# Masking the last heads of a convolution from PSUM, and the order of three steps at the seam of two stages (one core)

## The chip, the cores and the metric

One core of a Trainium2 chip. The metric is the time of one execution on the device in microseconds; lower is better. The time before is the median of three runs.

## The reference, cut to what matters

```
def reference(x, length, slot, log_dt, C, log_A_real, A_imag, D, W, b, lora_As, lora_Bs):
    # x: (32, 64, 1024) fp32: batch, heads, positions
    K = 2 * real(einsum('hn,hnl->hl', Ct, exp(P)))        # a kernel of 1024 lags for each head, 64 modes
    y = causal convolution of x with K, per head, + x * D
    y = y * (arange(1024)[None, :] < length[:, None])     # mask by position and batch element
    x = x + y                                             # called x1 below
    A, Bm = lora_As[slot], lora_Bs[slot]                  # (1024, 16), (16, 1024) for each batch element
    return x + x @ W.T + b + 2 * (x @ A) @ Bm
```

## The kernel before, in words

Stage one is the convolution. The 1024 positions are 8 blocks of 128 and the 64 heads 8 groups of 8. TensorE multiplies each head's inputs with a Toeplitz block of the first 128 lags and with powers of the modes, applied to states that VectorE carries from block to block (`scan`). The outputs of group 2 and later are made by `outputs(g)`, four steps r of two heads each, in turn in two banks of `psY`; ScalarE copies each step into `x` with `take_y(g, r)`, and the product of a step waits until the bank of two steps before is copied (`y_taken`). The last group, 7, is made by `last_local` and `last_states` in `psU`, a bank for each two heads, so it waits for no copy; `y_ready` counts finished steps, `y_taken` copied ones (it starts at 2).

Stage two is the matrix product in 16 tiles of two batch elements (128 rows: 2 x 64 heads). For each tile VectorE makes x1 = xt + x * mask (`make_x1`, for the first tile `x1_early`), ScalarE rounds it to fp32r (`xs_hi`, `split_x`), VectorE subtracts for the rest (`xs_lo`, `low_x`). TensorE's `tile(t, u)` adds up three products: xs_hi with w_hi (L592), xs_lo with w_hi (L597), xs_hi with w_lo (L606), sixteen instructions each, and behind each half of the last one a product of the stacked h and the stacked B (L610), which brings LoRA and the bias. `lora_h` (L579), the product of x1 with A for two tiles at once, stands in each even tile between the two halves of L597 and waits for the x1 of the tile after (`x1_ready`). VectorE then sums it into `h_stk` (`stack_h`), and stacks B's high and low parts in `b_stk` (`stack_b`). Tiles alternate between `psU[:, 0:4]` and `psU[:, 4:8]`, the banks of heads 0 to 3 and 4 to 7 of group 7.

The weights are split in stage one: VectorE adds the identity to a slice of W (`eye_w`), ScalarE rounds it (`split_w(g)`, L680), VectorE subtracts (`low_w(g)`, L901). `split_w(0)` also waits for `bias_ready`, as the bias parts that VectorE adds in L1117 lie in the memory of that slice of `w_hi`.

Every engine has one queue, written out by hand, in which a waiting instruction holds all behind it. Around the seam they are: TensorE: `outputs(4)`, `(5)`, `(6)`, `last_local(7)`, `last_states(7)`, tiles. ScalarE: L776 to L792, then `gather_a` (A of the first tiles), `split_first` for the first 56 heads (`EARLY`), the four `take_y(7, r)`, the conversion of the other 8 heads (L830), then a loop over tiles. VectorE: `low_w`, the first 56 heads of x1, the last 8 (both in `x1_early`, L1133 and L1136; `taken` is the count of copies that it waits for), `low_x`, `stack_b`, `make_x1` for tile 1, `stack_h`, then the loop. SP issues the loads: for tile t + 2 the rows of A and B, once `a_ready` and `b_ready` of tile t have come, and `xt` behind `h_ready` and `xs_lo_ready`; the stores of tile t stand behind those. POOL does nothing here.

`stack_b` for tile 0 has in front of it only the load of B and a credit that is given at the start. L533 holds products without a reader, of a constant with itself, at the start of the kernel.

Of the kernel before, what the change touches and what calls it, by code (L numbers as in the profile page):

```python
# [25 lines left out]
ALU = mybir.AluOpType  # L26
ACT = mybir.ActivationFunctionType
# [4 lines left out]
P = 128  # L32
B, H, L = 32, 64, 1024
N = 64
Q = 128
ND = L // Q
G = 8
NG = H // G
# [3 lines left out]

WARM = 18
WARM_GAP = 3
PI = 3.141592653589793
TWO_PI = 6.2831850
ROUND = 12582912.0
# [9 lines left out]
C_J, C_EYE, C_M2, C_OFF, C_OFFX, C_LPOS, C_EXP, C_BM, C_SEL, C_FIRST, C_END = (  # L57
    0, 129, 257, 321, 322, 323, 331, 355, 483, 485, 486)
# [23 lines left out]
def conv_then_lora(nc, xT, xB, par, dvec, lens, slots, wT, bias2, loraA, loraB, consts, out):  # L82
# [5 lines left out]
    with ExitStack() as ctx:  # L88
        def sb(name, shape, dt=F32, stack=ctx):
            return stack.enter_context(nc.sbuf_tensor(name, shape, dt))  # L90

        def sem(name):
            return ctx.enter_context(nc.semaphore(name))
# [36 lines left out]
        cst = sb("cst", [P, C_END])  # L130
        slot_ids = sb("slot_ids", [1, B], I32)
        credit = sb("credit", [1, 8])
        mask = sb("mask", [P, ND, B])
# [32 lines left out]
        xt = [sb("xt0", [P, ND, 2, H], stack=two), None]  # L166
# [9 lines left out]
        zt = sb("zt", [P, ND, 2, H], stack=two)  # L176
        xs_hi, xs_lo = [], []
# [6 lines left out]
        psU = ctx.enter_context(nc.psum_tensor("psU", [P, G, 256], F32))  # L184
        psY = ctx.enter_context(nc.psum_tensor("psY", [P, 2, 512], F32))
        psV = ctx.enter_context(nc.psum_tensor("psV", [P, 2, 512], F32))
# [35 lines left out]
        krow_ready = sem("krow_ready")  # L222
# [4 lines left out]
        y_ready = sem("y_ready")  # L227
        y_taken = sem("y_taken")
# [13 lines left out]
        x1_first = sem("x1_first")  # L242
        first_hi = sem("first_hi")
        first_masked = sem("first_masked")
        xs_hi_ready = sem("xs_hi_ready")
# [30 lines left out]
        def y_done(g):  # L276
            return y_at[g, G // 2 - 1] + 1
# [5 lines left out]
        HS = CG + 4  # L283

        EARLY = H - G
        YQ = G // 2

        def k_bank(q):
# [131 lines left out]
        def _(pe):  # L420
# [89 lines left out]

            def outputs(g, part=range(YQ)):
                for r in part:

                    at = y_at[g, r]
                    pe.wait_ge(y_taken, at + 1)
                    for k in range(2):
                        c = 2 * r + k
                        if c == 0:
                            pe.wait_ge(toep_ready[g % 2], (g // 2) * 16)
                        pe.matmul(psY[:, at % 2, k * 256:(k + 1) * 256], toep[g % 2][:, c, :], x[:, g * G + c, :],  # L520
                                  start=True, stop=False)
                        if c == 0:

                            pe.wait_ge(scan_step, STEPS * (UNIT_OF[g] + 1))
                        mm = pe.matmul(psY[:, at % 2, k * 256 + B:(k + 1) * 256], pows[PB[g]][:, c, 1:NJ],  # L525
                                       states(g)[:, c, :, :].rearrange("p d b -> p (d b)"), start=False, stop=True)
                    mm.then_inc(y_ready, 1)
# [8 lines left out]
            make_k_direct(0, 2)  # L536
            for _ in range(WARM_GAP):
                pe.matmul(psY[:, 1, 0:256], cst[:, C_EYE:C_EYE + P], cst[:, 0:256], start=True, stop=True)
# [17 lines left out]
            make_v(6, 6)  # L556
            outputs(3, range(3, YQ))
            inject(6)
# [4 lines left out]
            make_k(7, 7)  # L563
            for r in range(1, YQ):
                direct(1, r)
# [4 lines left out]
            last_states(7)  # L570


            pe.wait_ge(bias_ready, 2)
            pe.wait_ge(ones_made, 2)

# [44 lines left out]
        def _(act):  # L620
# [55 lines left out]
            def split_w(g):  # L676
                act.wait_ge(w_eye, g + 1)
                if g == 0:
                    act.wait_ge(bias_ready, 1)
                act.activation(w_hi[:, g, :], w_raw[:, g, :], ACT.Copy).then_inc(w_hi_ready, 1)  # L680

            def take_y(g, r):

                act.wait_ge(y_ready, y_at[g, r] + 1)
                y = psY[:, y_at[g, r] % 2, :].rearrange("p (a f) -> p a f", a=2)
                if g == NG - 1:
                    y = psU[:, 2 * r:2 * r + 2, :]
                act.activation(x[:, g * G + 2 * r:g * G + 2 * r + 2, :], y, ACT.Copy).then_inc(y_taken, 1)  # L688
# [85 lines left out]
            take_y(1, 3)  # L774
            for r in range(YQ):
                take_y(4, r)  # L776
            take_y(5, 0)
            take_y(5, 1)
            split_w(0)
            take_y(5, 2)  # L780
            split_w(1)
            take_y(5, 3)
            split_w(4)
# [18 lines left out]
            def gather_a(t, u, i):  # L802
                act.wait_ge(in_a[u], i * 32 + 32)
                act.activation(a_f[u][:].rearrange("p c (k r) -> p c k r", k=2),
                               a_raw[u][:].rearrange("p k (c r) -> p c k r", r=R), ACT.Copy).then_inc(a_ready, 1)
# [17 lines left out]

            gather_a(0, 0, 0)
            split_first(slice(0, EARLY), 1)
            for r in range(YQ):
                take_y(NG - 1, r)
            act.wait_ge(first_hi, 1)
            act.wait_ge(x1_first, 2)
            act.activation(xs_hi[0][:].rearrange("p d (b h) -> p d b h", b=2)[:, :, :, EARLY:H],  # L830
                           xt[0][:, :, :, EARLY:H], ACT.Copy).then_inc(xs_hi_ready, 1)
            with act.Fori(0, NT // 2 - 1) as i:
                for u in range(2):
                    t = i * 2 + u
# [10 lines left out]
        def _(dve):  # L845
# [12 lines left out]
            def col(k, n=1):  # L858
                return tmp[:, k * H:(k + n) * H]
# [100 lines left out]
            dve.wait_ge(rates_ready, 2)  # L960
            mark(dve.tensor_scalar(col(20), theta, TURN / (2 * PI), None, ALU.mult))
            raw = mark(dve.tensor_scalar(col(21), theta, TURN / (2 * PI), ROUND * TURN, ALU.mult, ALU.add))
            dve.tensor_scalar(freq[:], theta, 1.0 / (2 * PI), None, ALU.mult).then_inc(freq_ready, 1)
            dve.wait_ge(dve_step, raw)
# [163 lines left out]
            def x1_early(rows, n, taken):  # L1128

                dve.wait_ge(y_taken, taken)  # L1130
                z = x[:].rearrange("p h (d b) -> p d b h", b=B)[:, :, 0:2, rows]
                m = mask[:, :, 0:2].unsqueeze(3).to_broadcast([P, ND, 2, rows.stop - rows.start])
                dve.tensor_tensor(zt[:, :, :, rows], z, m, ALU.mult).then_inc(first_masked, 1)  # L1133
                dve.wait_ge(in_xt[0], 16)
                dve.wait_ge(first_masked, n)
                dve.tensor_tensor(xt[0][:, :, :, rows], xt[0][:, :, :, rows], zt[:, :, :, rows],  # L1136
                                  ALU.add).then_inc(x1_first, 1)

            def make_x1(t, u, i):

                z = x[:].rearrange("p h (d b) -> p d b h", b=B)[:, :, bass.ds(t * 2, 2), :]
                m = mask[:, :, bass.ds(t * 2, 2)].unsqueeze(3).to_broadcast([P, ND, 2, H])
                dve.tensor_tensor(zt[:], z, m, ALU.mult).then_inc(z_masked, 1)  # L1143
                dve.wait_ge(in_xt[u], i * 16 + 16)
                dve.wait_ge(z_masked, t)
                dve.tensor_tensor(xt[u][:].rearrange("p d b h -> p (d b h)"),  # L1146
                                  xt[u][:].rearrange("p d b h -> p (d b h)"),
                                  zt[:].rearrange("p d b h -> p (d b h)"), ALU.add).then_inc(x1_ready, 1)

            def low_x(t, u):  # L1150

                dve.wait_ge(xs_hi_ready, t + 1)
                dve.tensor_tensor(xs_lo[u][:].rearrange("p d f -> p (d f)"),  # L1153
                                  xt[u][:].rearrange("p d b h -> p (d b h)"),
                                  xs_hi[u][:].rearrange("p d f -> p (d f)").bitcast(F32),
                                  ALU.subtract).then_inc(xs_lo_ready, 1)

            def stack_b(t, u, i):

                dve.wait_ge(in_b[u], i * 32 + 32)  # L1160
                dve.wait_ge(out_ready, t * 2 + 2)
                dve.tensor_copy(b_stk[u][0:32, :], b_raw[u][:]).then_inc(b_hi_ready, 1)
                dve.tensor_copy(b_stk[u][32:64, :], b_raw[u][:]).then_inc(b_hi_ready, 1)
                dve.wait_ge(b_hi_ready, t * 2 + 2)
                dve.tensor_tensor(b_stk[u][64:96, :], b_raw[u][:], b_stk[u][0:32, :].bitcast(F32),  # L1165
                                  ALU.subtract).then_inc(b_ready, 1)
# [17 lines left out]
                                  ALU.subtract).then_inc(h_step, 1)  # L1184

            x1_early(slice(0, EARLY), 1, 2 + (NG - 1) * YQ)
            x1_early(slice(EARLY, H), 2, 2 + NG * YQ)
            low_x(0, 0)
            stack_b(0, 0, 0)
            make_x1(1, 1, 0)  # L1190
            stack_h(0, 0)
            with dve.Fori(0, NT // 2 - 1) as i:
                for u in range(2):
# [71 lines left out]
```

## Time and profile before

| | |
|---|---|
| median of 3 runs | 342.23 us (342.21 to 342.51) |
| the profiled execution's own time | 342.31 us |
| span in the profile | 340.5 us |
| granted TensorE clock, mean | 1.00 |
| TensorE, VectorE, ScalarE busy | 319.4, 265.1, 130.8 us |

The span runs from the first to the last instruction. Timeline rows give the start in us from the span's start, the duration (of all instructions of a merged row together), engine, line, operation, written tile <- read tiles, shape and count, and in brackets the idle time in front and what released the engine. TensorE's fp32 products are two instructions each, and a modelled end can lie behind the next start. Stage one ends at 137.4 us, tile 0 runs from 139.3 to 153.7 us, the last product ends at 337.4 us.

### The profile page before, as it was taken

How to read it: one execution, taken by the hardware profiler on the slowest of the kernel's cores; microseconds unless marked ns; L12 is line 12 of the kernel's file. 1: busy time of each engine (PE TensorE's matmuls, PEld its weight loads, DVE VectorE, ACT ScalarE, POOL GpSimd, SP SyncE). 2: the span in 40 equal slices, each digit the busy share in tenths (PEclk: the TensorE clock that was granted, in tenths of full speed). 3: DMA queues.
4: the chain of work that ended last, by engine and by line, in shares of the span. 5: the costliest groups of instructions: out<-in, count | busy, mean ns of one | idle time of the engine just before them, and what ended most of it. 6: DMA issues, size and time to landing. Idle time of an engine off the chain costs nothing.

```text
span 340.5 us, 5471 instructions
## 1 busy us (share of the span) xinstructions
PE 319.4 (94%) x1866; PEld 269.2 (79%) x1866; DVE 265.1 (78%) x439; ACT 130.8 (38%) x237; POOL 4.6 (1%) x18
## 2 busy tenths in 40 slices
PE   0698999999999989789999999999999999999996
PEld 0586999999999979668878788787788788788784
DVE  6998799799999987789579489399399399398440
ACT  5989758955333367212311311211211231132011
POOL 0400000000000000000000000000000000000000
PEclk9999999999999999999999999999999999999999
DMA  7901996049826544034233223232333323323011
GB/s 233 418 20 21 346 301 206 0 124 404 280 82 229 171 147 117 0 94 154 77 108 123 82 103 123 92 122 93 100 121 113 114 91 108 123 88 119 10 62 62
DMA packets 23595, 45.81 MB, mean 135 GB/s; under 512 B 2764, under 2 KB 13468, under 8 KB 22174
## 3 DMA queue, kind: packets, MB, share of 16 engines
q1 hardware_dynamic: 23362, 45.37, 39.7%
q10 hardware_dynamic: 220, 0.28, 0.2%
q8 instruction: 7, 0.11, 0.1%
q14 instruction: 6, 0.05, 0.0%
HBM read 37.15 MB, written 8.50 MB: 134 GB/s over the span
## 4 chain that ended last, share of the span: by engine, by line
PE 79%; DVE 15%; ACT 2%; issue 2%; DMA 1%; DVEq 0%; ACTq 0%
PE psU L606 18%; PE psU L597 17%; PE psU L592 16%; PE psY L490 7%; PE psU L447 5%; PE psY L520 3%; PE psV L433 3%; PE psY L525 3%; PE psY L579 2%; PE psU L610 2%; DVE st L927 1%; DVE sx L925 1%; DVE sa L922 1%; DVE sx L924 1%; DVE st L930 1%
## 5 line engine op out<-in xcount | busy, mean ns | idle before, releaser
L812 ACT ACTIVATE res<-psU 128x512 f32<-128x512 f32 x32 | 19.2, 599 | 136.1 <-PE psU L610 136.1
L606 PE MATMUL psU<-w_lo,xs_hi 128*128 128x512 f32 x256 | 64.9, 395 | 0.0
L597 PE MATMUL psU<-w_hi,xs_lo 128*128 128x512 f32 x256 | 64.4, 398 | 0.0
L592 PE MATMUL psU<-w_hi,xs_hi 128*128 128x512 f32 x256 | 62.4, 395 | 2.0 <-ACT xs_hi L830 2.0
L592 PEld LDWEIGHTS psU<-w_hi,xs_hi 128*128 128x128 f32 x256 | 47.9, 187 | 14.0 <-issue 2.3
L606 PEld LDWEIGHTS psU<-w_lo,xs_hi 128*128 128x128 f32 x256 | 48.1, 188 | 11.7
L597 PEld LDWEIGHTS psU<-w_hi,xs_lo 128*128 128x128 f32 x256 | 47.3, 187 | 12.6 <-issue 1.6
L490 PEld LDWEIGHTS psY<-x,window 128*128 128x128 f32 x256 | 36.4, 191 | 1.6 <-issue 0.8
L490 PE MATMUL psY<-x,window 128*128 128x256 f32 (+7 forms) x256 | 37.7, 307 | 0.0
L1174 DVE COPY h_sum<-psY 32x128 f32<-32x128 f32 x16 | 4.5, 279 | 38.2 <-PE psY L579 38.0
L1143 DVE TENSOR_TENSOR zt<-x,mask 128x1024 f32 (+1 forms) x15 | 30.0, 2003 | 0.5
L688 ACT ACTIVATE x<-psY 128x512 f32<-128x512 f32 x28 | 16.6, 592 | 25.5 <-PE psY L490 14.3
L626 ACT ACTIVATE turn<-cst,tmp 128x128 int32<-128x128 f32 x64 | 25.6, 482 | 1.5 <-ACT krow L667 1.2
L520 PE MATMUL psY<-x,toep 128*128 128x256 f32 x80 | 24.1, 383 | 1.3 <-ACT x L688 1.3
L799 ACT ACTIVATE xs_hi<-xt 128x1024 fp32r<-128x1024 f32 x15 | 15.9, 1059 | 23.1 <-DVE xt L1146 22.5
L525 PE MATMUL psY<-st,pows 128*128 128x224 f32 x80 | 21.7, 352 | 0.0
L533 PE MATMUL psV<-cst 128*128 128x256 f32 x36 | 10.1, 451 | 11.8 <-DVE modes L973 11.8
L1153 DVE TENSOR_TENSOR xs_lo<-xt,xs_hi 128x1024 fp32r<-128x1024 f32 x16 | 19.6, 1226 | 1.4 <-ACT xs_hi L830 0.4
L447 PE MATMUL psU<-x,vin 128*128 128x224 f32 x96 | 19.5, 356 | 0.8 <-issue 0.6
L1165 DVE TENSOR_TENSOR b_stk<-b_raw,b_stk 32x1024 fp32r<-32x1024 f32 x16 | 19.5, 1217 | 0.6
L1146 DVE TENSOR_TENSOR xt<-xt,zt 128x1024 f32<-128x1024 f32 x15 | 18.4, 1226 | 1.6
L533 PEld LDWEIGHTS psV<-cst 128*128 128x128 f32 x36 | 8.3, 233 | 13.2 <-issue 11.7
(140 smaller groups left out, 377.6 us busy)
## 6 DMA issues: line engine op xcount, KB each, us to landing
x<-xT SPq DMA_DIRECT2D x8, 1024.0 KB, 9.5
window<-kdir SPq DMA_DIRECT2D x16, 512.0 KB, 5.6
xt<-xB SPq DMA_DIRECT2D x16, 512.0 KB, 3.3
out<-res SPq DMA_DIRECT2D x32, 256.0 KB, 2.0
toep<-kpad SPq DMA_DIRECT2D x6, 512.0 KB, 8.3
w_raw<-wT SPq DMA_DIRECT2D x1, 2048.0 KB, 16.0
w_raw<-wT SPq DMA_DIRECT2D x2, 1024.0 KB, 4.7
a_raw<-loraA SPq DMA_DIRECT2D x32, 64.0 KB, 1.8
```

Source lines behind the costliest of these rows:

```text
L447: mm = pe.matmul(psU[:, c, 0:(ND - 1) * B], vin[:, c, :], x[:, q * G + c, 0:(ND - 1) * B], start=True, stop=True)
L490: mm = pe.matmul(psY[:, at % 2, k * 256 + lag * B:(k + 1) * 256], window[:, i % 4, lag * Q:lag * Q + Q], x[:, i, 0:(ND - lag) * B], start= ...
L520: pe.matmul(psY[:, at % 2, k * 256:(k + 1) * 256], toep[g % 2][:, c, :], x[:, g * G + c, :], start=True, stop=False)
L525: mm = pe.matmul(psY[:, at % 2, k * 256 + B:(k + 1) * 256], pows[PB[g]][:, c, 1:NJ], states(g)[:, c, :, :].rearrange("p d b -> p (d b)"), ...
L592: pe.matmul(acc[:, cols], xs_hi[u][:, c, :], w_hi[:, c, cols], start=(c == 0), stop=False)
L597: pe.matmul(acc[:, cols], xs_lo[u][:, c, :], w_hi[:, c, cols], start=False, stop=False)
L606: pe.matmul(acc[:, cols], xs_hi[u][:, c, :], w_lo[:, c, cols], start=False, stop=False)
L626: a = act.activation(turn[gen_at[q] % 3][:, c, :], cst[:, C_J + 1:C_J + NJ], ACT.Identity, bias=cst[:, C_OFF:C_OFF + 1], scale=rate[:, q * ...
L812: act.activation(res[u][:, 512 * half:512 * half + 512], psU[:, 4 * u + 2 * half:4 * u + 2 * half + 2, :].rearrange("p a f -> p (a f)"), A ...
L1143: dve.tensor_tensor(zt[:], z, m, ALU.mult).then_inc(z_masked, 1)
L1153: dve.tensor_tensor(xs_lo[u][:].rearrange("p d f -> p (d f)"), xt[u][:].rearrange("p d b h -> p (d b h)"), xs_hi[u][:].rearrange("p d f -> ...
L1165: dve.tensor_tensor(b_stk[u][64:96, :], b_raw[u][:], b_stk[u][0:32, :].bitcast(F32), ALU.subtract).then_inc(b_ready, 1)
```

## The change

Five edits. In TensorE's queue two products without a reader (`WARM_TILE`, written to `psV`) follow `last_states(7)`. In ScalarE's, `take_y(5, 2)` moves ahead of `split_w(0)`. The last 8 heads of the first tile are parted into 56 to 59, masked from `x` once their copies are there, and 60 to 63 (`LATE`), masked by VectorE straight from `psU` (`x1_last`, which waits for `y_ready`). ScalarE converts the two parts one by one, the last ahead of the copies (7, 2) and (7, 3), which only later tiles need. On VectorE `make_x1` for the second tile goes ahead of `stack_b` for the first and waits for all copies.

```diff
@@ -42,6 +42,7 @@
 
 WARM = 18
 WARM_GAP = 3
+WARM_TILE = 2
 PI = 3.141592653589793
 TWO_PI = 6.2831850
 ROUND = 12582912.0
@@ -283,6 +284,7 @@
         HS = CG + 4
 
         EARLY = H - G
+        LATE = H - 4
         YQ = G // 2
 
         def k_bank(q):
@@ -569,6 +571,10 @@
             last_local(7)
             last_states(7)
 
+
+            pe.wait_ge(krow_ready, NG * 3)
+            for _ in range(WARM_TILE):
+                pe.matmul(psV[:, 0, 0:256], cst[:, C_EYE:C_EYE + P], cst[:, 0:256], start=True, stop=True)
 
             pe.wait_ge(bias_ready, 2)
             pe.wait_ge(ones_made, 2)
@@ -776,8 +782,8 @@
                 take_y(4, r)
             take_y(5, 0)
             take_y(5, 1)
+            take_y(5, 2)
             split_w(0)
-            take_y(5, 2)
             split_w(1)
             take_y(5, 3)
             split_w(4)
@@ -823,12 +829,15 @@
 
             gather_a(0, 0, 0)
             split_first(slice(0, EARLY), 1)
-            for r in range(YQ):
+            for r in range(YQ - 2):
                 take_y(NG - 1, r)
-            act.wait_ge(first_hi, 1)
-            act.wait_ge(x1_first, 2)
-            act.activation(xs_hi[0][:].rearrange("p d (b h) -> p d b h", b=2)[:, :, :, EARLY:H],
-                           xt[0][:, :, :, EARLY:H], ACT.Copy).then_inc(xs_hi_ready, 1)
+            split_first(slice(EARLY, LATE), 2)
+            act.wait_ge(first_hi, 2)
+            act.wait_ge(x1_first, 3)
+            act.activation(xs_hi[0][:].rearrange("p d (b h) -> p d b h", b=2)[:, :, :, LATE:H],
+                           xt[0][:, :, :, LATE:H], ACT.Copy).then_inc(xs_hi_ready, 1)
+            take_y(NG - 1, YQ - 2)
+            take_y(NG - 1, YQ - 1)
             with act.Fori(0, NT // 2 - 1) as i:
                 for u in range(2):
                     t = i * 2 + u
@@ -1136,6 +1145,18 @@
                 dve.tensor_tensor(xt[0][:, :, :, rows], xt[0][:, :, :, rows], zt[:, :, :, rows],
                                   ALU.add).then_inc(x1_first, 1)
 
+            def x1_last():
+
+                dve.wait_ge(y_ready, y_done(NG - 1))
+                rows = slice(LATE, H)
+                n = H - LATE
+                z = psU[:, G - n:G, :].rearrange("p h (d b) -> p d b h", b=B)[:, :, 0:2, :]
+                m = mask[:, :, 0:2].unsqueeze(3).to_broadcast([P, ND, 2, n])
+                dve.tensor_tensor(zt[:, :, :, rows], z, m, ALU.mult).then_inc(first_masked, 1)
+                dve.wait_ge(first_masked, 3)
+                dve.tensor_tensor(xt[0][:, :, :, rows], xt[0][:, :, :, rows], zt[:, :, :, rows],
+                                  ALU.add).then_inc(x1_first, 1)
+
             def make_x1(t, u, i):
 
                 z = x[:].rearrange("p h (d b) -> p d b h", b=B)[:, :, bass.ds(t * 2, 2), :]
@@ -1184,10 +1205,12 @@
                                   ALU.subtract).then_inc(h_step, 1)
 
             x1_early(slice(0, EARLY), 1, 2 + (NG - 1) * YQ)
-            x1_early(slice(EARLY, H), 2, 2 + NG * YQ)
+            x1_early(slice(EARLY, LATE), 2, NG * YQ)
+            x1_last()
             low_x(0, 0)
+            dve.wait_ge(y_taken, 2 + NG * YQ)
+            make_x1(1, 1, 0)
             stack_b(0, 0, 0)
-            make_x1(1, 1, 0)
             stack_h(0, 0)
             with dve.Fori(0, NT // 2 - 1) as i:
                 for u in range(2):
```

## Rows read from the trace of the kernel before

**Rows 1.** Page: busy time, share of the span and instructions of each engine.

```profile
...
PE 319.4 (94%) x1866; PEld 269.2 (79%) x1866; DVE 265.1 (78%) x439; ACT 130.8 (38%) x237; POOL 4.6 (1%) x18
```

**Rows 2.** Timeline of TensorE around the seam: start, duration, instructions, idle before.

```profile
...
121.92 0.59 PE L520 MATMUL psY<-x,toep 128*128 128x256 f32 x2
...
124.14 0.70 PE L520 MATMUL psY<-x,toep 128*128 128x256 f32 x2 [1.25 <-ACT x L688]
...
130.72 3.62 PE L501 MATMUL psU<-x,toep 128*128 128x256 f32 x16
...
139.33 4.00 PE L592 MATMUL psU<-w_hi,xs_hi 128*128 128x512 f32 x16 [1.97 <-ACT xs_hi L830]
...
146.51 1.08 PE L579 MATMUL psY<-xt,a_f 128*32 128x128 f32 x32 [1.31 <-DVE xt L1146]
```

**Rows 3.** Chain of waits, in order of time: start, duration, engine, tile, line.

```profile
...
137.40 0.61 ACT x L688
...
153.85 3.74 PE psU L592 x16
...
165.53 3.74 PE psU L592 x16
...
178.40 3.73 PE psU L592 x16
```

**Rows 4.** Timeline of ScalarE around the seam.

```profile
...
122.55 1.06 ACT L680 ACTIVATE w_hi<-w_raw 128x1024 fp32r<-128x1024 f32 x1 [2.26 <-DVE w_raw L897]
123.51 0.58 ACT L688 ACTIVATE x<-psY 128x512 f32<-128x512 f32 x1
123.98 1.05 ACT L680 ACTIVATE w_hi<-w_raw 128x1024 fp32r<-128x1024 f32 x1
...
129.80 1.05 ACT L680 ACTIVATE w_hi<-w_raw 128x1024 fp32r<-128x1024 f32 x1
...
134.96 0.95 ACT L818 ACTIVATE xs_hi<-xt 128x896 fp32r<-128x896 f32 x1 [1.92 <-DVE xt L1136]
135.82 2.18 ACT L688 ACTIVATE x<-psU 128x512 f32<-128x512 f32 x4
138.89 0.31 ACT L830 ACTIVATE xs_hi<-xt 128x128 fp32r<-128x128 f32 x1 [0.89 <-DVE xt L1136]
```

**Rows 5.** Timeline of VectorE from the first tile's x1 on.

```profile
...
132.02 1.71 DVE L1133 TENSOR_TENSOR zt<-x,mask 128x896 f32<-128x896 f32 x1
133.84 1.09 DVE L1136 TENSOR_TENSOR xt<-xt,zt 128x896 f32<-128x896 f32 x1
138.03 0.37 DVE L1133 TENSOR_TENSOR zt<-x,mask 128x128 f32<-128x128 f32 x1 [3.10 <-ACT x L688]
138.50 0.29 DVE L1136 TENSOR_TENSOR xt<-xt,zt 128x128 f32<-128x128 f32 x1
...
140.37 0.68 DVE L1162 CAST b_stk<-b_raw 32x1024 fp32r<-32x1024 f32 x1
...
143.05 1.99 DVE L1143 TENSOR_TENSOR zt<-x,mask 128x1024 f32<-128x1024 f32 x1
145.14 1.23 DVE L1146 TENSOR_TENSOR xt<-xt,zt 128x1024 f32<-128x1024 f32 x1
147.21 0.28 DVE L1174 COPY h_sum<-psY 32x128 f32<-32x128 f32 x1 [0.85 <-PE psY L579]
...
149.32 0.28 DVE L1183 TENSOR_TENSOR h_stk<-h_f,h_stk 32x128 fp32r<-32x128 f32 x1
```

**Rows 6.** Line L533, the products without a reader: ns min/median/max.

```profile
...
L533 PE MATMUL psV<-cst x36: 379/379/765, 11.8 to 21.5; 128*128 128x256 f32 x36
```

**Rows 7.** Stretch between stages: busy time of each engine, granted clock, DMA.

```profile
...
137.40:139.30 1.90, 0.00 (x0) 0.00 (x0) 0.73 (x3) 1.01 (x3) 0.00 (x0) 1.00 0.00 0
```

**Rows 8.** Timeline of SP's issues: the load of x for tile 2.

```profile
...
147.36 0.33 SPq L376 DMA_DIRECT2D xt<-xB  x1
```

**Rows 9.** Tile xt: its loads, all sixteen, from issue to landing.

```profile
...
DMA to landing us min/median/max: 3.1/3.3/5.4
```
## The prediction

> **What bounds the kernel now.** I read the page first: TensorE is busy for 319.4 of 340.5 us [rows 1]. Nothing beside it is short of time, so only TensorE's gaps are worth anything, and only where the products behind them move up with them. TensorE's own timeline shows three gaps in the stretch that the change touches [rows 2]. At 124.14 it has stood for 1.25 us until ScalarE's copy of the outputs L688; at 139.33, the start of the first tile, for 1.97 us until the conversion L830; at 146.51, in the middle of that tile, for 1.31 us until VectorE's sum L1146. From 153.85 on the chain of waits is products alone, tile after tile [rows 3]: a microsecond won before that is won at the end. The rest of the work is to say what is late next at each gap.
>
> The time is made against the profiled execution: 342.31 us, span 340.5, so 1.81 lie around the span and stay. It is 0.08 above the median of 342.23, which I disregard beside the terms below.
>
> **Edit 1: the copy of (5, 2) goes ahead of the split of weight slice 0.** Today ScalarE stands from 120.29 to 122.55 in front of that split, which also waits for the bias sum, and only then takes (5, 2) at 123.51 [rows 4]. The outputs of group 6 need that copy for their buffer. Their products take (130.72 - 124.14 - 0.10) / 4 = 1.62 us a step, 0.10 being the slower restart (taken from the first pair after the wait, 0.70 against 0.59 shown for a usual pair) [rows 2]. The last half step of group 5 begins at 121.92, so TensorE is free at 121.92 + 0.81 = 122.73, and (5, 2) was ready about 1.4 us earlier, while ScalarE had nothing to do. The copy costs nothing and (6, 0) starts at 122.73.
>
> Late next is (6, 1), which needs the copy of (5, 3); that still stands behind two splits. ScalarE's starts are 0.96 apart from split to copy and 0.47 from copy to split [rows 4]. I leave the first split at 122.55: I don't see why it begins that late, so up to 0.4 us more could be won, and this end stays for the range. Then second split 123.50, copy 124.45, done 125.03 (copies last 0.58), TensorE 0.05 later as today: 125.08. A step and a restart later (6, 2) begins at 126.80; today it begins at 124.14 + 0.10 + 2 x 1.62 = 127.48. TensorE gains 0.67 and last_local begins at 130.05.
> ScalarE gains less. It is a chain of split, copy, split, copy by then: the last split starts at about 129.20 instead of 129.80 [rows 4]. The first mask multiply of VectorE starts 1.17 us behind that split's end, at 132.02 today [rows 4, 5], after one more weight subtraction. So it, its sum and the conversion of the first 56 heads (134.96 today) move by **0.60**, not 0.67.
>
> **Edit 2: the last four heads.** Today, after the last product of group 7: copy 137.40, multiply 138.03, sum 138.50, conversion 138.89, tile at 139.33 [rows 2 to 5]. Afterwards the copy leaves this chain, but a second small piece (heads 56 to 59) stands in it. The conversion starts at 134.36; copies (7, 0) and (7, 1) follow at 135.22 (0.86 behind, as 134.96 to 135.82) and 135.71 (four take 2.18 today, so about 0.5 each when none waits), and end at 136.30 [rows 4].
> Steps on 64 elements are not in the trace. Upper end for each: its time on 128 elements, 0.37, 0.29 and 0.31. Lower end: half of that, were there no fixed part. I take the straight line through the larger forms: multiply 1.71 for 896 against 0.37 for 128, sum 1.09 against 0.29, conversion 0.95 against 0.31 [rows 4, 5], so 64 elements less save 0.11, 0.07 and 0.05 (nearer to the upper end). The distances of start to start shrink from 0.47, 0.39 and 0.44 to 0.36, 0.32 and 0.39.
> VectorE: early multiply 136.33, sum 136.69, over at 136.91; last multiply 136.94. Group 7 is ready at 137.38 - 0.67 = 136.71 on TensorE, so that wait is already past: VectorE, not TensorE, is late. Last sum 137.30, conversion 137.62, tile at **138.01**. The conversion of heads 56 to 59 (137.01 to 137.3) ends before ScalarE is wanted again. With edit 1 undone the same chain gives 138.61. So edit 2 is worth 139.33 - 138.61 = **0.72**, edit 1 the 0.60. If no size were saved, these steps would cost some 0.45 more; if there were no fixed part, about 0.5 less.
> The last multiply reads PSUM in place of SBUF. The nearest rows: VectorE's copy of 32x128 out of PSUM takes 0.28 and its operation on 32x128 in SBUF 0.28 as well [rows 5]. I take no difference. Both read single elements far apart (heads lie 256 elements from each other), in PSUM as in SBUF. Upper end: as slow again, 0.26 more; below nothing I see no reason to go.
> The Trainium skill (VectorE: DVE Perf Modes, "The TRN2 errata") has a fixed part of 120 cycles for a PSUM source against 58 for SBUF at 0.96 GHz. That would be an estimate of 0.065 us more on this chain and 0.065 more in the time; the rows of equal 0.28 don't show it.
>
> The two products without a reader run on TensorE behind group 7, from 136.71. They are the form of L533, whose instructions take 0.379 each in the middle, two to a product [rows 6], with starts closer than that: over by about 137.7, 0.3 before the tile. Their price is nothing while that cover holds. They win nothing either: the granted clock is 1.00 in the gap of today [rows 7], and the restart's 0.10 comes from weights that can't be loaded before the conversion is done. The wait in front of them is for key rows that ScalarE copied ahead of group 4's outputs, in the same queue.
>
> The copies (7, 2), (7, 3) go behind the conversion, 137.8 to about 138.9. Queued behind them is only gather_a for the second tile. Who waits: VectorE's x1 of the second tile, which comes after low_x. Today what follows low_x begins 1.48 behind the conversion (138.89, 140.37) [rows 4, 5], so now 1.43 behind 137.62, at 139.05. Just in time, and a slip of up to 1.3 costs nothing (below).
>
> **Edit 3: x1 of the second tile ahead of stacking B.** Today VectorE stacks B from 140.37 to 143.05 and only then makes x1, over at 146.37 [rows 5]. Afterwards x1 runs 139.05 to 142.37 (3.32 as today). TensorE reaches the LoRA products behind sixteen L592 and eight L597, 3.74 + 1.87 + 0.10 for the restart [rows 3], at 143.72: no wait, 1.3 in hand. Tile 0 took 153.85 - 139.33 = 14.52; the undisturbed one takes 178.40 - 165.53 = 12.87, with the restart 12.97. Worth **1.55**, more than the 1.31 of idle, because the second restart goes too.
> Late next: stacking B 142.40 to 145.08, then stack_h 2.39 (147.21 to 149.60) [rows 5] to 147.5. TensorE wants both 2.34 before the tile's end (8 of L606 at 3.74 / 16 each and two stack products of the same length), at 150.98 - 2.34 = 148.64: 1.1 in hand. On SP the loads for tile 2 wait for the stacked B. x of tile 2 was issued at 147.36 [rows 8], 4.3 behind B, so now at 149.4 or before; with 3.3 us to land (5.4 at most) [rows 9] it is there at 152.7, VectorE's sum wants it at about 153.4. A late landing holds VectorE, then stack_h of tile 1, wanted at 150.98 + 11.68 - 2.34 = 160.3.
>
> **Sum.** 0.60 + 0.72 + 1.55 = 2.87; 342.31 - 2.87 = 339.44. I say 339.4.
>
> **Rivals.**
> A. The copy buys nothing (11%). For: 122.55 isn't explained, and two splits still stand before (5, 3). Against: 0.67 on TensorE follows from starts alone. 342.31 - 2.27 = 340.0.
> B. The stacks are late at the first tile (6%). For: 1.1 in hand only, and VectorE has no gap there. Against: all its durations are known. Up to all of edit 3 goes: 340.0 to 341.0, with a new wait of TensorE in front of the first L610.
> C. The two products run into the tile (3%). At the longest L533, 0.765 [rows 6], four take 3.06 from 136.71 to 139.77: the tile starts 1.76 late, 341.2. Against: TensorE comes straight from work at full clock.
> D. Slower: the load of tile 2 (6%). B stacked 2 us later than today delays the issue of x; with landing time T VectorE's sum starts at 149.4 + T and stack_h is over 3.66 later. TensorE waits from T = 7.2 on; from T = 10.1 the time is above today's, and at T = 11.5 it is 342.31 + 1.4 = 343.7. For: SP's queue is in order and its issue already takes 4.3. Against: 5.4 is the longest of sixteen. 4 of the 6% I give to slower by over 0.2%, 2 to less.
> The change might not do what it says at the last four heads: if reading PSUM gained nothing there, VectorE being late anyway, it is 342.31 - 2.15 = 340.2, which lies within the forecast's range.
>
> **Numbers.** The forecast has 74%. Its own range is 339.0 (0.4 from the earlier split; that and the sizes' lower end together are not likely) to 340.2 (0.45 for sizes, 0.26 for PSUM). With A and part of B the range is 338.9 to 340.7. About 0.2% (0.7 us) is what a measurement of this kernel can tell from none: every case but D is faster by more than that: 0.94; within 0.02; slower 0.04.
>
> **What would show it.** Right: no wait of TensorE at 122.7 but one of about 0.7 near 124.4, put down to L688; tile 0 at about 138.0 with a gap of about 0.3 behind the two products; LoRA products directly behind the eighth L597; tile 1 at about 151.0; 340.5 - 2.9 = 337.6 of span. Wrong: any wait before L610 or L606 of tiles 0 or 1, a tile start after 138.5, a mask multiply from PSUM above 0.4, the first multiply of 56 heads not before 131.6, or a granted clock under 1.00.

## The result, and the profile after

| | before | after |
|---|---|---|
| median | 342.37 us (6 runs, 342.21 to 342.52) | 339.86 us (6 runs, 339.13 to 340.06) |
| profiled execution: own time / span | 342.31 / 340.5 | 340.06 / 338.2 |
| ratio after : before, 95% interval | | 0.9922 (0.991 to 0.9933) |

The forecast was 339.4 in a range of 338.9 to 340.7. The total fits, but it is made of terms that came out differently and partly cancel: the edits brought 3.10 us at the seam, not 2.87, and 0.85 of that is lost again in the profiled execution, for a reason that lies 100 us ahead of the first edit.

The page of the kernel after:

```profile
span 338.2 us, 5482 instructions
...
PE 320.9 (95%) x1870; PEld 270.6 (80%) x1870; DVE 265.1 (78%) x441; ACT 131.1 (39%) x238; POOL 4.7 (1%) x18
```

TensorE around the seam, the same view as [rows 2] (line numbers have moved: L522 is the old L520, L598 the old L592, L585 the old L579, L577 the two new products):

```profile
...
123.57 0.59 PE L522 MATMUL psY<-x,toep 128*128 128x256 f32 x2
...
125.62 0.70 PE L522 MATMUL psY<-x,toep 128*128 128x256 f32 x2 [0.27 <-ACT x L694]
...
130.58 3.62 PE L503 MATMUL psU<-x,toep 128*128 128x256 f32 x16
134.04 3.19 PE L508 MATMUL psU<-st,pows 128*128 128x224 f32 x16
137.06 1.03 PE L577 MATMUL psV<-cst 128*128 128x256 f32 x4
138.47 4.00 PE L598 MATMUL psU<-w_hi,xs_hi 128*128 128x512 f32 x16 [0.38 <-ACT xs_hi L837]
...
144.27 1.08 PE L585 MATMUL psY<-xt,a_f 128*32 128x128 f32 x32
...
151.44 3.89 PE L598 MATMUL psU<-w_hi,xs_hi 128*128 128x512 f32 x16
```

Of the three waits one is left at 125.62, with 0.27 us, and one ahead of tile 0 at 138.47, with 0.38, where 1.97 stood. The two products without a reader fill part of that stretch: without them it is 1.24 (e5_no_products below). The wait ahead of L585 is gone: its row has no bracket. Tile 0 runs from 138.47 to 151.44, 12.97 us against 14.36 (139.33 to 153.69) before.

ScalarE, as in [rows 4] (L686 the splits, L694 the copies, L824 and L837 the conversions):

```profile
...
122.15 0.60 ACT L694 ACTIVATE x<-psY 128x512 f32<-128x512 f32 x1 [1.02 <-PE psY L527]
123.08 2.00 ACT L686 ACTIVATE w_hi<-w_raw 128x1024 fp32r<-128x1024 f32 x2 [0.33 <-DVE b_stk L1126]
124.99 0.58 ACT L694 ACTIVATE x<-psY 128x512 f32<-128x512 f32 x1
...
134.93 0.95 ACT L824 ACTIVATE xs_hi<-xt 128x896 fp32r<-128x896 f32 x1 [2.02 <-DVE xt L1145]
135.78 1.07 ACT L694 ACTIVATE x<-psU 128x512 f32<-128x512 f32 x2
137.51 0.26 ACT L824 ACTIVATE xs_hi<-xt 128x64 fp32r<-128x64 f32 x1 [0.66 <-DVE xt L1145]
138.08 0.26 ACT L837 ACTIVATE xs_hi<-xt 128x64 fp32r<-128x64 f32 x1 [0.32 <-DVE xt L1157]
138.25 1.07 ACT L694 ACTIVATE x<-psU 128x512 f32<-128x512 f32 x2
```

VectorE, as in [rows 5]; the first row is the last step of the scan, L1126 the bias sum, L1155 the multiply from PSUM:

```profile
...
121.05 0.69 DVE L939 TENSOR_TENSOR st<-st,sx 128x512 f32<-128x512 f32 x1
121.77 1.22 DVE L1126 TENSOR_TENSOR b_stk<-scratch 2x1024 fp32r<-2x1024 f32 x1
...
136.88 0.26 DVE L1142 TENSOR_TENSOR zt<-x,mask 128x64 f32<-128x64 f32 x1 [1.99 <-ACT x L694]
137.25 0.23 DVE L1145 TENSOR_TENSOR xt<-xt,zt 128x64 f32<-128x64 f32 x1
137.50 0.23 DVE L1155 TENSOR_TENSOR zt<-psU,mask 128x64 f32<-128x64 f32 x1
137.76 0.23 DVE L1157 TENSOR_TENSOR xt<-xt,zt 128x64 f32<-128x64 f32 x1
...
139.51 1.98 DVE L1164 TENSOR_TENSOR zt<-x,mask 128x1024 f32<-128x1024 f32 x1
141.59 1.23 DVE L1167 TENSOR_TENSOR xt<-xt,zt 128x1024 f32<-128x1024 f32 x1
...
144.16 1.22 DVE L1186 TENSOR_TENSOR b_stk<-b_raw,b_stk 32x1024 fp32r<-32x1024 f32 x1
...
147.52 0.28 DVE L1204 TENSOR_TENSOR h_stk<-h_f,h_stk 32x128 fp32r<-32x128 f32 x1
```

The last step of the scan starts at 121.05. In the kernel before it starts at 120.20, although nothing ahead of it was changed. So this execution runs 0.85 us late long before the seam, and times at the seam are compared from that step on: the distance from it to tile 0 was 139.33 - 120.20 = 19.13 and is 138.47 - 121.05 = 17.42. That is 1.71 us, and 1.39 more lie inside tile 0, 3.10 together. 3.10 - 0.85 = 2.25 = 342.31 - 340.06.

Where the 0.85 comes from shows at the very start. TensorE after, the opening products (L535, the old L533) and `make_v`, the first products that are used, behind them:

```profile
...
11.80 10.98 PE L535 MATMUL psV<-cst 128*128 128x256 f32 x36 [11.80 <-DVE modes L982]
22.62 1.95 PE L435 MATMUL psV<-rot,pows 128*128 128x128 f32 x16
```

They take 10.98 us where they took 10.13, and `make_v` begins at 22.62 instead of 21.78. A stretch of 1.6 us in both kernels, before first and after second (from the left: length; TensorE busy and its instructions, then the same for weight loads, VectorE, ScalarE and POOL; the granted clock; DMA):

```profile
...
16.30:17.90 1.60, 1.60 (x9) 1.39 (x9) 1.60 (x10) 1.60 (x5) 0.00 (x0) 1.00 0.69 282
```

```profile
...
16.30:17.90 1.60, 1.60 (x6) 1.28 (x5) 1.60 (x10) 1.60 (x6) 0.00 (x0) 1.00 0.54 215
```

Before, TensorE had nine instructions in flight there, after only six: the products, which begin at half their later pace (0.765 and 0.379 us for one, [rows 6]), came up to it some 1.6 us later. The column of the granted clock says 1.00 in both, so it doesn't record this. All fourteen profiles fit: where the opening products of the kernel take 10.21 us or less, the last scan step starts 108.42 to 108.45 behind the first of them (ten profiles), and where they take 10.54 to 10.98 it starts 108.72 to 109.25 behind (four).

### The profile page after: what moved, and what is told of

Same layout as the page of the kernel before. It is cut to its first block, busy times and chain, and to the rows that moved or that the text cites. A ratio compares the mean times of both kernels' runs of the same rounds, so it can differ in the third digit from the quotient of the medians.

```text
span 338.2 us, 5482 instructions
## 1 busy us (share of the span) xinstructions
PE 320.9 (95%) x1870; PEld 270.6 (80%) x1870; DVE 265.1 (78%) x441; ACT 131.1 (39%) x238; POOL 4.7 (1%) x18
## 4 chain that ended last, share of the span: by engine, by line
PE 81%; DVE 12%; ACT 4%; issue 1%; DMA 1%; DVEq 0%; ACTq 0%
PE psU L603 18%; PE psU L598 18%; PE psU L612 18%; PE psY L492 7%; PE psU L449 5%; PE psV L435 3%; PE psV L535 3%; PE psY L585 2%; PE psU L616 2%; PE psY L522 2%; PE psY L527 2%; ACT w_hi L686 2%; DVE st L936 1%; DVE sx L934 1%; DVE sa L931 1%; DVE sx L933 1%
## 5 line engine op out<-in xcount | busy, mean ns | idle before, releaser
L598 PE MATMUL psU<-w_hi,xs_hi 128*128 128x512 f32 x256 | 62.4, 395 | 0.4 <-ACT xs_hi L837 0.4
L598 PEld LDWEIGHTS psU<-w_hi,xs_hi 128*128 128x128 f32 x256 | 47.9, 187 | 12.4 <-issue 0.8
L694 ACT ACTIVATE x<-psY 128x512 f32<-128x512 f32 x28 | 16.6, 593 | 26.5 <-PE psY L492 14.4
L522 PE MATMUL psY<-x,toep 128*128 128x256 f32 x80 | 24.1, 383 | 0.3 <-ACT x L694 0.3
L535 PE MATMUL psV<-cst 128*128 128x256 f32 x36 | 11.0, 480 | 11.8 <-DVE modes L982 11.8
L535 PEld LDWEIGHTS psV<-cst 128*128 128x128 f32 x36 | 8.9, 250 | 13.5 <-issue 11.8
```

What stands on the lines that cost most here:

```text
L535: pe.matmul(psV[:, 0, 0:256], cst[:, C_EYE:C_EYE + P], cst[:, 0:256], start=True, stop=True)
L598: pe.matmul(acc[:, cols], xs_hi[u][:, c, :], w_hi[:, c, cols], start=(c == 0), stop=False)
```

## The experiments

"Distance" is from the last scan step to tile 0, "tile 0" its length to the start of tile 1, both by the timeline; "low clock" counts executions with a mean granted clock below 0.997. The row "before" has its distances from its own profile, and its three medians and numbers of runs are of the three chips, in the order in which the kernels below ran on them (to e4_products, to e8_after_again, the rest). The ratios are against the kernel before on the same chip.

| kernel | distance | tile 0 | median us (runs) | ratio (95%) | low clock |
|---|---|---|---|---|---|
| before | 19.13 | 14.36 | 342.47 (35), 342.26 (11), 342.49 (17) | | 19 of 63 |
| e1_copy | 18.14 | 14.52 | 341.54 (12) | 0.9976 (0.9967 to 0.9986) | 11 of 12 |
| e2_late | 18.31 | 14.36 | 341.63 (11) | 0.9975 (0.9966 to 0.9984) | 0 |
| e3_x1 | 19.13 | 12.96 | 341.44 (12) | 0.9979 (0.9962 to 0.9997) | 4 of 12 |
| e4_products | 19.13 | 14.35 | 342.38 (11) | 0.9994 (0.9985 to 1.0003) | 0 |
| e5_no_products | 17.43 | 12.97 | 339.31 (6) | 0.9911 (0.9895 to 0.9926) | 0 |
| e6_opening16 | 17.43 | 12.96 | 339.22 (5) | 0.9907 (0.9891 to 0.9922) | 0 |
| e7_both_psum | 17.19 | 12.97 | 339.21 (5) | 0.9904 (0.9888 to 0.9919) | 0 |
| e8_after_again | 17.43 | 12.97 | 339.26 (6) | 0.9911 (0.9897 to 0.9926) | 0 |
| e9_x1_products | 19.13 | 12.97 | 341.16 (6) | 0.9957 (0.9944 to 0.9969) | 0 |
| e10_psum_opening | 17.18 | 12.98 | 338.86 (4) | 0.989 (0.9875 to 0.9905) | 0 |
| e11_two_copies | 17.00 | 12.95 | 338.88 (4) | 0.9891 (0.9877 to 0.9906) | 0 |
| e12_before16 | 19.12 | 14.36 | 342.38 (12) | 0.9991 (0.9982 to 0.9999) | 5 of 12 |

**The copy of (5, 2) alone.**

```diff
-            split_w(0)
             take_y(5, 2)
+            split_w(0)
```

> The kernel before with the copy of (5, 2) ahead of the split of weight slice 0, nothing else. My sum: the first tile starts 0.60 us earlier, counted from the last step of the scan (today 139.33 - 120.20 = 19.13, then 18.53), time about 0.6 below before. Rival 1 (the profile after the change): the first split itself starts 0.3 earlier behind the bias sum, so 18.2 and 0.9 below. Rival 2 (the copy buys nothing): 19.13 and the time of before. In all runs the length of the opening products L533 is read too: 10.13 before, 10.98 after the change, which moved the whole kernel by 0.85. If that belongs to the execution and not to the edit, it is 10.13 or 10.98 here without any rule, and the time is the above plus 0 or 0.85.

Distance 18.14: 0.99 earlier, and the median 0.93 below, rival 1. ScalarE's first split in this kernel:

```profile
...
121.99 2.00 ACT L680 ACTIVATE w_hi<-w_raw 128x1024 fp32r<-128x1024 f32 x2 [0.32 <-DVE b_stk L1117]
```

The bias sum began at 120.68 and takes 1.22, so the split starts 0.09 behind its end. In the kernel before it was 122.55 against 122.15, 0.40 behind; in every profile here in which the copy comes after the split (the kernel before and five more) it is 0.40, in every one in which it comes ahead (eight) 0.09 or 0.10. So the order itself takes 0.31 off the split's start, beyond the copy's own wait. Why ScalarE starts 0.3 later there, after standing for 2.3 us, no run settles. The profile of the kernel before names VectorE's L897 as what ended that wait [rows 4]. That sum did end at 122.48, but by the code the split doesn't ask for it, and in this kernel it starts without it.

The 0.99 is what TensorE gained. The products of group 7 begin 9.54 behind the last scan step, where it was 10.52:

```profile
...
129.50 3.62 PE L501 MATMUL psU<-x,toep 128*128 128x256 f32 x16
```

That is the 0.67 of the forecast and the 0.31. VectorE's first mask multiply moved by 0.88 only (10.94 against 11.82), but with the last heads handled as before, tile 0 waits for group 7 and not for it.

The profiled execution shows something else too. TensorE:

```profile
...
138.10 5.54 PE L592 MATMUL psU<-w_hi,xs_hi 128*128 128x512 f32 x16 [1.97 <-ACT xs_hi L830]
143.49 2.03 PE L597 MATMUL psU<-w_hi,xs_lo 128*128 128x512 f32 x8
145.45 1.08 PE L579 MATMUL psY<-xt,a_f 128*32 128x128 f32 x32
...
152.62 0.63 PE L592 MATMUL psU<-w_hi,xs_hi 128*128 128x512 f32 x2
```

The sixteen L592 take 5.54 us, not 4.00. The stretches of this kernel, up to tile 0, its start, and what follows (columns as above):

```profile
...
135.90:138.10 2.20, 0.24 (x2) 0.00 (x1) 0.76 (x3) 1.31 (x4) 0.00 (x0) 1.00 0.00 0
138.10:141.90 3.80, 3.79 (x10) 3.02 (x11) 3.70 (x5) 0.18 (x1) 0.00 (x0) 0.55 0.00 0
141.90:145.40 3.50, 3.50 (x16) 2.57 (x14) 3.13 (x2) 0.17 (x1) 0.00 (x0) 1.00 0.13 39
```

TensorE stood idle for 1.97 us, and directly after the granted clock is 0.55 on average for 3.8 us, that is mostly the lower level, 1.2 in place of 2.4 GHz, then full again. It cost 1.54 us, of which the LoRA wait of 1.31 behind it swallowed most: tile 0 is only 0.16 longer. Eleven of the twelve executions show the low mean clock, against 8 of 35 for the kernel before on the same chip, with the same stretch of 1.97; no run says why.

**The last heads alone.** `e2_late` is the changed kernel with the copy behind the split, no products and the x1 of tile 1 behind stacking B. Against the kernel before, VectorE's part:

```diff
...
-            x1_early(slice(EARLY, H), 2, 2 + NG * YQ)
+            x1_early(slice(EARLY, LATE), 2, NG * YQ)
+            x1_last()
...
```

> The kernel before with the last eight heads in two pieces and the last four masked from PSUM, without the two products and without the other edits. My sum: the first tile starts 0.72 earlier (18.4 from the last scan step), the LoRA wait stays at 1.3, time 0.7 below before. Rival: VectorE is the late one anyway and PSUM gains nothing, the distance stays at 19.0 or above and the time is that of before. Opening products 10.13 or 10.98, with 0 or 0.85 on top.

Distance 18.31, 0.82 earlier where 0.72 were expected, and the LoRA wait is 1.31 as before; the median is 0.84 below. The rival is out.

**x1 alone.**

```diff
-            stack_b(0, 0, 0)
             make_x1(1, 1, 0)
+            stack_b(0, 0, 0)
```

> The kernel before with x1 of the second tile ahead of stacking B, nothing else. My sum: 1.55 below before. Rival (the profile after the change, tile 0 from 138.47 to 151.44 against 139.33 to 153.69, both by the timeline): 1.39. Rival B: a new wait of TensorE before the first L610 takes up to all of it. Opening products 10.13 or 10.98, with 0 or 0.85 on top.

TensorE, the start of tile 0 and of tile 1:

```profile
...
139.37 4.00 PE L592 MATMUL psU<-w_hi,xs_hi 128*128 128x512 f32 x16 [1.97 <-ACT xs_hi L830]
...
152.33 3.89 PE L592 MATMUL psU<-w_hi,xs_hi 128*128 128x512 f32 x16
```

12.96 us, 1.40 less than before: the rival's number. No wait in front of L610. The median says only 1.0, for its twelve executions fall in two groups: eight at full clock lie at 340.83 to 341.95, four with a low clock at 342.56 to 343.57. Here the 1.97 us ahead of tile 0 are followed by no LoRA wait, and a fallen clock costs its full price, about 1.7 from the lowest of one group to the lowest of the other.

**The products alone.**

```diff
             last_states(7)
+            pe.wait_ge(krow_ready, NG * 3)
+            for _ in range(WARM_TILE):
+                pe.matmul(psV[:, 0, 0:256], cst[:, C_EYE:C_EYE + P], cst[:, 0:256], start=True, stop=True)
```

> The kernel before with the two products without a reader behind group 7, nothing else. My sum: they end at about 138.4, 0.9 before the tile; distance from the last scan step 19.13, time that of before within 0.1. Rival 1: they keep TensorE at pace and the first tile gets shorter than 14.36, up to 0.1 below before. Rival 2: what is in TensorE's queue shifts the opening, so that the opening products take 10.98 in nearly every run and the time is 0.85 above before.

Nothing moves: 19.13, 14.35, and a ratio that holds 1. Rival 1 and 2 are out: tile 0 got no shorter, and the opening took 9.48 here. But of eleven executions none had a low clock, and the kernel before had it in 8 of 35 on the same chip.

**The changed kernel without the products.** The same lines taken out of it.

> The changed kernel without the two products without a reader. As forecast they win nothing: same time as the changed kernel on the same chip within 0.1, with the same spread. Rival, from the run with the copy alone: behind an idle stretch the granted clock can fall to half for some 3.5 us (there the sixteen L592 of tile 0 took 5.54 in place of 4.00). Then some of the executions here are longer by about 1.5 us, since no LoRA wait absorbs it any more, and the changed kernel has none of these.

339.31 against 339.26 for the changed kernel on the same chip, and no low clock in six. In this kernel TensorE stands 1.24 us ahead of tile 0, not 1.97. The rival expected the fall here, and in six executions it didn't come.

**Sixteen opening products in the changed kernel.**

```diff
-WARM = 18
+WARM = 16
```

> The changed kernel with 16 instead of 18 products without a reader at the start of the kernel. Theory: 0.85 of the profiled execution came from the opening products ending at 22.78 instead of 21.9, because they came up to full pace later; two fewer take 0.86 off, so even a late one ends at 21.9 and make_v isn't held. Then the slow executions move to the fast ones: median 339.1 to 339.3 against 339.1 to 339.9 for 18, and the last scan step begins at 120.2. Rival: with fewer products the pace comes up later still, or is lost again by make_v, and the time is the same or above.

Median 339.22, all five within 339.16 to 339.41; the last scan step starts at 120.20. The changed kernel beside it had 339.23 to 339.29 four times and 339.61 and 339.81. The later ones are gone, the others stay. Five and six executions are few; e12_before16 below has more.

**Heads 56 to 59 from PSUM as well.** `x1_psum` is `x1_last` for any rows. The first copies of group 7 now wait until VectorE has read its banks.

```diff
...
-            x1_early(slice(EARLY, LATE), 2, NG * YQ)
-            x1_last()
+            x1_psum(slice(EARLY, LATE), 2, y_done(NG - 1) - 2)
+            x1_psum(slice(LATE, H), 3, y_done(NG - 1))
...
+            act.wait_ge(first_masked, 2)
             for r in range(YQ - 2):
                 take_y(NG - 1, r)
```

> The changed kernel with heads 56 to 59 masked straight from PSUM as well, so that VectorE's early piece waits for TensorE and not for two copies of ScalarE. Theory: today VectorE's early piece is the late one (group 7 is done at 137.08, the last multiply starts only at 137.50). Then the last multiply starts at about 137.1 and tile 0 some 0.4 earlier than in the changed kernel (distance from the last scan step 17.0 instead of 17.4), time 0.4 below it. Rival: ScalarE's queue, or the read of PSUM beside it, is what is late: no gain.

VectorE, the two multiplies from PSUM:

```profile
...
135.60 0.23 DVE L1155 TENSOR_TENSOR zt<-psU,mask 128x64 f32<-128x64 f32 x1 [0.87 <-PE psU L508]
...
137.11 0.23 DVE L1155 TENSOR_TENSOR zt<-psU,mask 128x64 f32<-128x64 f32 x1 [1.03 <-PE psU L508]
```

The last scan step is at 120.89 here, so the last multiply comes 16.22 behind it, against 137.50 - 121.05 = 16.45 in the changed kernel. VectorE was late by 0.23, not by 0.4, and the distance is 17.19. The direction was right, the size too large, and the time doesn't show it: 339.21 against 339.26 is within the spread, where 0.4 was expected. The profiled execution has a late opening, 10.93, so its own 339.66 can't show it either.

**The changed kernel once more.**

> The changed kernel once more, on the chip of the three others, as their measure. Sum of the three single edits as measured (0.99 for the copy by distance, 0.82 for the last heads, 1.40 for x1) is 3.2, the profile after gives 3.1: so 339.2 where the opening products are not late, 340.0 where they are (10.98).

339.26 against 342.26: 3.00 below, with the opening at 10.12 and the last scan step at 120.28. That is close to the 3.10 at the seam. In the six runs of the result five lay near 339.9, the profiled one with its late opening among them, and one at 339.13; of the six of e8_after_again two lie higher, at 339.61 and 339.81. Only the profiled executions show their opening, so for the others this is inferred. Distances of the single edits, 0.99 and 0.82, make 1.81 where both together make 1.71: alone, the copy passes on TensorE's gain; with the last heads changed VectorE is the late one, and it passes on VectorE's 0.88.

**x1 and the products, in the kernel before.** The edits of e3_x1 and e4_products together.

> The kernel before with x1 of the second tile ahead of stacking B and the two products, nothing else. With x1 alone six executions lay at 340.8 to 341.1 and six at 341.8 to 343.6, in a kernel where TensorE stands 1.97 us ahead of tile 0. Theory: part of these had the clock fall in tile 0 behind that stretch, which no LoRA wait absorbs any more, and the two products shorten the stretch to 1.1 and prevent it. Then all lie within 340.8 to 341.9, the upper ones by the opening products alone (up to 0.85). Rival: the spread is of another origin, and some lie above 342.3 here too.

All within 340.72 to 341.50, no low clock in six, against four in twelve with x1 alone (six without one would happen about once in eleven times at that share, so it is the rest of the table that carries this). Between the two products and tile 0 TensorE stands 1.11 us here.

**PSUM for both pieces, and 16 opening products.** The edits of e6_opening16 and e7_both_psum together.

> The changed kernel with heads 56 to 59 masked from PSUM too, and 16 opening products. The first measured 17.19 us from the last scan step to tile 0 against 17.43, the second took the late openings away. If they add up: median 339.0, all within 338.9 to 339.2, last scan step at 120.2, tile 0 at 137.4. Rival: the opening products of 16 come up later in some executions, and a spread of 0.5 stays.

338.86, distance 17.18, last scan step at 120.39 (in this execution TensorE's first product starts at 11.95, not at 11.8). They add up in the profile. The version is 3.6 below before on the same chip. Its ratio of 0.989 against 0.9911 of e8_after_again, from another chip and with intervals that overlap, doesn't show that it beats the changed kernel too; the distance, 17.18 against 17.43, does for the seam.

**And the copy of (5, 3) too.**

```diff
             take_y(5, 2)
             split_w(0)
-            split_w(1)
             take_y(5, 3)
+            split_w(1)
```

> The kernel of e10_psum_opening with the copy of (5, 3) ahead of the split of slice 1 as well. TensorE's wait of 0.27 (and the restart's 0.10) at (6, 1) goes, so group 7 is done 0.37 earlier. Theory: there TensorE is the last that the final mask waits for, so tile 0 starts 0.37 earlier and the time is 338.65. Rival: ScalarE's chain of splits, copies and conversions is as late, because the same work stands in it; then 0 to 0.1.

Neither. Tile 0 comes at 17.00, 0.18 earlier and not 0.37. TensorE, the second half of (6, 1) and the first of (6, 2):

```profile
...
125.34 0.59 PE L522 MATMUL psY<-x,toep 128*128 128x256 f32 x2
...
126.39 0.70 PE L522 MATMUL psY<-x,toep 128*128 128x256 f32 x2
```

The wait at (6, 1) is gone, but the next pair starts 1.05 later and not 0.81, and takes 0.70, the mark of a restart: a shorter wait has moved there. By starts it is 0.24, where (6, 1) was 0.43 late, and the difference is the 0.18 that was won. The median is the same, 338.88.

**Sixteen opening products in the kernel before.**

> The kernel before with 16 instead of 18 opening products, nothing else. Of 46 executions of before, 35 and 11 in the two calls, 13 took over 342.8. If late opening products are their cause, none of these is left here: all within 342.1 to 342.6. Rival: they come from the clock falling in tile 0 or from elsewhere (the copy alone showed that fall at no visible loss, as the LoRA wait behind it absorbs 1.3 of it), and a third stays above 342.8 or the share is halved.

No execution of twelve above 342.59, against seven of 17 of the kernel before on the same chip above 342.6. The five with a low clock lie at 342.42 to 342.59, the seven others at 341.98 to 342.51: here a fall costs 0.2. So what lies above 342.6 goes with the last two opening products, most easily read as a late opening; no profile of such an execution was at hand. The two effects are not independent: in the kernel before 17 of the 19 executions with a low clock lie above 342.6, and 5 of the 44 others. Three of these 5 lie at 343.20 to 343.46, so the longest times don't need both. No run explains either. (Of the 46 earlier executions of the kernel before 12 lay over 342.8, not 13.)

## Why the prediction was right or wrong, point by point

- **Edit 1, 0.60 forecast, 0.99 measured.** The mechanism held: TensorE's step (6, 0) follows without a wait, one wait is left at (6, 1), and ScalarE's chain of splits decides. What failed is "I leave the first split at 122.55": it starts 0.31 earlier by the new order, which I had kept only as an end of the range. TensorE's wait at (6, 1) is therefore not about 0.7: by starts, as the forecast counts, it is 0.43 (125.62 - 123.57 - 1.62), and the profile's bracket has 0.27. The other 0.08 is no miss: alone, the edit passes on TensorE's 0.67 (with the 0.31: 0.98), and the 0.60 is for the changed kernel, where VectorE's 0.88 was measured, 0.28 more than forecast.
- **Edit 2, 0.72 forecast, 0.82 measured.** The line through the larger forms was right: 0.26, 0.23, 0.26 for 64 elements. The 0.10 is the distance from the last multiply to its sum: 0.26 and not 0.36. About 0.03 of it is the shorter multiply; the rest goes with the wait for a load that the late piece doesn't have between the two, which no run tests alone. PSUM costs nothing here: the multiply takes 0.225 from PSUM and 0.259 from SBUF on the same form. The rule of the Trainium skill (VectorE: DVE Perf Modes, "The TRN2 errata") of a larger fixed part for a PSUM source, 0.065 by my estimate from it, isn't borne out by this form; the measurement decides. "VectorE, not TensorE, is late" was right, by 0.23 (e7_both_psum). The end of "some 0.45" for sizes not saved comes to 0.41 from its own rows (0.11, 0.07, 0.11, 0.07, 0.05); nothing hangs on it.
- **The products.** "They win nothing either" holds for this change as a whole (e5_no_products). The reason that I gave, the clock of 1.00 in the gap before, was one execution's. In 19 of 63 the mean clock is low, and the one profile of such an execution (e1_copy) shows the fall behind that gap. With a gap of 1.15 to 1.24 and no products none of 17 executions had it (e2_late, e5_no_products), and none of 17 with the products and 1.10 to 1.11 left (e4_products, e9_x1_products). So in the changed kernel the shorter gap is enough, and the products alone would have done it too.
- **Edit 3, 1.55 forecast, 1.39 to 1.40 measured.** The wait went completely, nothing took its place, and the tile took the 12.97 that was forecast for it. Today's 14.52 was wrong by a slip in reading: 153.85 is a time of the chain of waits, where an instruction counts from its predecessor's end, and 139.33 one of the timeline. By the timeline alone tile 1 starts at 153.69, the 0.16 that are missing.
- **The sum.** 2.87 forecast, 3.10 measured at the seam, 3.00 between the medians of e8_after_again and before, 2.51 between the medians of the result. At the seam edit 1 gave 0.28 more, edit 2 0.10 more and edit 3 0.16 less. The difference to the last is most easily read as the late opening, of which the forecast knew nothing: shown for the profiled execution, inferred for the others. That the total came so near is in part the luck of errors that cancel.
- **Rivals.** A and B are out. C is out: the products end at 138.09 by the timeline, 0.38 ahead of the tile. D is out: the load of x for tile 2 was issued at 149.01, within the bound of 149.4 (the row of SP's timeline below), and VectorE's sum for that tile starts at 153.76 without a wait. The stack was complete at 147.80 and wanted at about 149.1: 1.3 in hand where 1.1 were expected.

```profile
...
149.01 0.33 SPq L378 DMA_DIRECT2D xt<-xB  x1
```

## What to carry to other kernels

Ahead of a stretch in which one engine works without a gap, take each of its waits, write down what comes last and what next, and shorten only as far as the next one. Compare two traces from an event that the change can't touch, not from zero: here 0.85 us of the difference had its place 100 us ahead of the first edit. When a wait is taken away, ask what it had been hiding: with x1 alone the LoRA wait went that had absorbed a fallen clock, and 4 of 12 executions lost what the edit had won.

## What the runs showed of the hardware that was not expected

TensorE's granted clock fell to the lower level behind an idle stretch of 1.97 us, but not each time. The mean clock was low in 39 of 99 executions of the four kernels with that stretch (the kernel before, e1_copy, e3_x1, e12_before16), and in none of 64 of kernels whose stretch is 1.24 us or less. Only one of the 39 has a profile (e1_copy), with an average of 0.55 over the 3.8 us behind the stretch; that the others fell at the same place is inferred. The length of the stretch isn't all: at 1.97 us the share ran from 8 of 35 to 11 of 12 between two kernels on one chip. By itself a fall costs 1.54 us (e1_copy) to about 1.7 (e3_x1), and 0.2 where a wait of 1.31 follows that absorbs it.

The opening products come to full pace at a time that differs from execution to execution, and the record of the clock shows 1.00 all the while. Eighteen of them end between 9.48 (e4_products) and 10.98 us (the profile after) behind their start. At half pace those 1.50 us of length are about 3 us of difference in when they came up, an estimate; between the two profiles shown above it is 1.6. Up to 10.21 delayed nothing behind them; 10.54 and more delayed the last scan step, and all behind it, by 0.3 to 0.8 (four profiles). With two fewer no late execution was left (5 of e6_opening16, 12 of e12_before16), at no cost in the median.
